# Shared-key attention: units of two heads with 256 queries in place of one head with 512

### What does this kernel compute?

```python
def _L1_attn_ref(x, Wq, bq, Wk, bk, Wv, bv, Wo, bo):   # x: (1, 2048, 128), after a layer norm
    D_MODEL, H, DK, DV = (128, 16, 64, 64)
    B, S, _ = x.shape
    q = (x @ Wq + bq).reshape(B, S, H, DK)
    k = x @ Wk + bk
    v = x @ Wv + bv
    scores = jnp.einsum('bshd,btd->bhst', q, k) / np.sqrt(DK).astype(x.dtype)
    w = jax.nn.softmax(scores, axis=-1)
    out = jnp.einsum('bhst,btd->bshd', w, v).reshape(B, S, H * DV)
    return out @ Wo + bo
x = L0_attn_x
...
x = x + _L1_attn_ref(_layernorm(x, axis=-1), L1_attn_Wq, ...)
...
```

### What was edited?

A unit becomes two heads with 256 queries each, kept side by side in the 512 columns (HEAD[0] and HEAD[1]); there are still 64 units. The queries are made, rounded and split in two pieces. In the values matmuls the two halves of the rows are now the two heads and no longer even and odd key tiles: 32 matmuls of 256 columns in place of 16 of 512. The denominators come from two matmuls with a matrix of ones, which puts each head's sum in all 64 rows of its values; VectorE inverts 128 x 256 numbers and scales the values with them before the output projection. The projection takes both heads in its 128 rows: two matmuls of 128 columns in place of four, with the output weights loaded once, two heads to a block. VectorE then adds 128 x 256 numbers to x in one instruction. TensorE's projection moves from the end of the third round into the fourth, ahead of the transposed maxima. VectorE's second addition moves from the third round to the fourth, behind the split maximum.

```diff
@@ -1322,10 +1322,13 @@
                     nc.vector.tensor_tensor(rows_, ps[:, 1, :].rearrange("p (t c) -> p t c", c=C), rows_, ALU.add).then_inc(f_added, 1)
 
 
-def shared_attention_stage(nc, stage, ps, x, xnT, const, wq, bq, WoD, k_hl, k_uh, V):
-
-    UNITS = GROUPS * HEADS
+def shared_attention_stage(nc, stage, ps, x, xnT, const, wq, bq, WoP, k_hl, k_uh, V):
+
+    PAIRS = HEADS // 2
+    HQ = QG // 2
+    UNITS = NT // HQ * PAIRS
     QW = QG * P
+    HEAD = (slice(0, HQ * P), slice(HQ * P, QW))
     RING = NT
     ST, MX, OB, XB = 0, 2, 6, 7
     DVE_TILES = (3, 6, 9, 12, 15)
@@ -1343,11 +1346,11 @@
         q_ml = [sb(f"q_ml{n}", [P, QW], F16) for n in range(4)]
         pT = [sb(f"pT{n}", [P, QW], F32) for n in range(RING)]
         acc = {who: [sb(f"acc_{who}{n}", [P, QW], F32) for n in range(2)] for who in ("pool", "dve")}
-        oT = [sb(f"oT{n}", [P, QW], F32) for n in range(2)]
+        oT = [sb(f"oT{n}", [P, HQ * P], F32) for n in range(2)]
+        ones = sb("ones", [P, HD], F32)
         negm = [sb(f"negm{n}", [P, QG], F32) for n in range(2)]
         m2 = [sb(f"m2{n}", [P, QG, 2], F16) for n in range(2)]
-        den, rden = sb("den", [P, QG], F32), sb("rden", [P, QG], F32)
-        den_summed = sem("den_summed")
+        rden = sb("rden", [P, HQ * P], F32)
         unit = sb("unit", [P, 1], F32)
 
         cleared = sem("cleared")
@@ -1357,8 +1360,8 @@
         st_ready, probs_ready, pv_done = sem("st_ready"), sem("probs_ready"), sem("pv_done")
         added = {who: sem(f"added_{who}") for who in ("pool", "dve")}
         merged, o_out = sem("merged"), sem("o_out")
-        den_ready, rden_ready, y_ready, y_added = sem("den_ready"), sem("rden_ready"), sem("y_ready"), sem("y_added")
-        CLEARED = 5
+        den_ready, rden_ready, o_scaled, y_ready, y_added = sem("den_ready"), sem("rden_ready"), sem("o_scaled"), sem("y_ready"), sem("y_added")
+        CLEARED = 6
 
         def is_unit(u):
             return 0 <= u < UNITS
@@ -1369,11 +1372,13 @@
         def _(pe):
             def queries(u):
 
-                g, h = divmod(u, HEADS)
+                g, pair = divmod(u, PAIRS)
                 wait(pe, y_added, u - 3)
                 wait(pe, q_low, u)
-                nc.tensor.matmul(ps[:, XB, :], wq[:, h].rearrange("p a e -> p (a e)"), xnT[:, g * QW:(g + 1) * QW],
-                                 start=True, stop=True).then_inc(q_made, 1)
+                for a in range(2):
+                    mm = nc.tensor.matmul(ps[:, XB, HEAD[a]], wq[:, 2 * pair + a].rearrange("p a e -> p (a e)"),
+                                          xnT[:, g * HQ * P:(g + 1) * HQ * P], start=True, stop=True)
+                mm.then_inc(q_made, 1)
 
             def for_maximum(u, m):
 
@@ -1412,9 +1417,9 @@
                     wait(pe, o_out, u)
                 pe.wait_ge(probs_ready, NT * u + 4 * r + 4)
                 for kt in range(4 * r, 4 * r + 4):
-                    a = kt % 2
-                    mm = nc.tensor.matmul(ps[a * HD:(a + 1) * HD, OB, :], V[:, kt, :], pT[kt % RING][:],
-                                          start=(kt < 2), stop=(kt >= NT - 2))
+                    for a in range(2):
+                        mm = nc.tensor.matmul(ps[a * HD:(a + 1) * HD, OB, HEAD[0]], V[:, kt, :], pT[kt % RING][:, HEAD[a]],
+                                              start=(kt == 0), stop=(kt == NT - 1))
                 mm.then_inc(pv_done, 1)
 
             def denominator(u):
@@ -1422,16 +1427,15 @@
                 pe.wait_ge(merged, u + 1)
                 if is_unit(u + 3):
                     pe.wait_ge(q_low, u + 4)
-                for m in range(QG):
-                    mm = nc.tensor.transpose(ps[:, XB, m * P:(m + 1) * P], acc["dve"][u % 2][:, m * P:(m + 1) * P], const["ident"][:])
+                for a in range(2):
+                    mm = nc.tensor.matmul(ps[a * HD:(a + 1) * HD, XB, HEAD[0]], ones[:], acc["dve"][u % 2][:, HEAD[a]], start=True, stop=True)
                 mm.then_inc(den_ready, 1)
 
             def output(u):
 
-                pe.wait_ge(o_out, u + 1)
-                pe.wait_ge(rden_ready, u + 1)
-                for m in range(QG):
-                    mm = nc.tensor.matmul(ps[:, XB, m * P:(m + 1) * P], oT[u % 2][:, m * P:(m + 1) * P], WoD[:, 1 + u % HEADS, :],
+                pe.wait_ge(o_scaled, u + 1)
+                for m in range(HQ):
+                    mm = nc.tensor.matmul(ps[:, XB, m * P:(m + 1) * P], oT[u % 2][:, m * P:(m + 1) * P], WoP[:, u % PAIRS, :],
                                           start=True, stop=True)
                 mm.then_inc(y_ready, 1)
 
@@ -1451,6 +1455,8 @@
                         values(u, r - 1)
                     elif r == 0 and is_unit(u - 1):
                         values(u - 1, 3)
+                    if r == 3 and is_unit(u - 1):
+                        output(u - 1)
                     if r == 3 and is_unit(u + 1):
                         turn_maximum(u + 1)
                     if is_unit(u):
@@ -1464,15 +1470,15 @@
                         queries(u + 2)
                     if r == 1 and is_unit(u - 1):
                         denominator(u - 1)
-                    if r == 2 and is_unit(u - 1):
-                        output(u - 1)
 
         @block.scalar
         def _(act):
             def high(u):
 
                 act.wait_ge(q_made, u + 1)
-                nc.scalar.activation(q_hh[u % 4][:], ps[:, XB, :], ACT.Identity, bias=bq[:, u % HEADS, :]).then_inc(q_hi, 1)
+                for a in range(2):
+                    op = nc.scalar.activation(q_hh[u % 4][:, HEAD[a]], ps[:, XB, HEAD[a]], ACT.Identity, bias=bq[:, 2 * (u % PAIRS) + a, :])
+                op.then_inc(q_hi, 1)
 
             def maximum_row(u):
 
@@ -1492,7 +1498,7 @@
 
                 act.wait_ge(pv_done, 4 * u + 4)
                 wait(act, y_ready, u - 1)
-                nc.scalar.activation(oT[u % 2][:], ps[:, OB, :], ACT.Copy).then_inc(o_out, 1)
+                nc.scalar.activation(oT[u % 2][:], ps[:, OB, HEAD[0]], ACT.Copy).then_inc(o_out, 1)
 
             act.wait_ge(cleared, CLEARED)
             high(0)
@@ -1533,8 +1539,11 @@
             def low(u):
 
                 dve.wait_ge(q_hi, u + 1)
-                nc.vector.scalar_tensor_tensor(out=q_ml[u % 4][HD:P, :], in0=ps[HD:P, XB, :], scalar=bq[HD:P, u % HEADS, :],
-                                               in1=q_hh[u % 4][HD:P, :], op0=ALU.add, op1=ALU.subtract).then_inc(q_low, 1)
+                for a in range(2):
+                    op = nc.vector.scalar_tensor_tensor(out=q_ml[u % 4][HD:P, HEAD[a]], in0=ps[HD:P, XB, HEAD[a]],
+                                                        scalar=bq[HD:P, 2 * (u % PAIRS) + a, :],
+                                                        in1=q_hh[u % 4][HD:P, HEAD[a]], op0=ALU.add, op1=ALU.subtract)
+                op.then_inc(q_low, 1)
 
             def add(u, n):
 
@@ -1558,20 +1567,18 @@
             def invert(u):
 
                 dve.wait_ge(den_ready, u + 1)
+                wait(dve, o_scaled, u)
+                nc.vector.reciprocal(rden[:], ps[:, XB, HEAD[0]]).then_inc(rden_ready, 1)
+                dve.wait_ge(rden_ready, u + 1)
+                dve.wait_ge(o_out, u + 1)
+                nc.vector.tensor_tensor(oT[u % 2][:], oT[u % 2][:], rden[:], ALU.mult).then_inc(o_scaled, 1)
+
+            def output(u):
+
+                rows = x[:, HQ * (u // PAIRS):HQ * (u // PAIRS) + HQ, :]
+                dve.wait_ge(y_ready, u + 1)
                 wait(dve, y_added, u)
-                nc.vector.tensor_reduce(den[:], ps[:, XB, :].rearrange("p (m n) -> p m n", n=P), AX_X, ALU.add).then_inc(den_summed, 1)
-                dve.wait_ge(den_summed, u + 1)
-                nc.vector.reciprocal(rden[:], den[:]).then_inc(rden_ready, 1)
-
-            def output(u):
-
-                dve.wait_ge(y_ready, u + 1)
-                dve.wait_ge(rden_ready, u + 1)
-                for m in range(QG):
-                    t = QG * (u // HEADS) + m
-                    op = nc.vector.scalar_tensor_tensor(out=x[:, t, :], in0=ps[:, XB, m * P:(m + 1) * P], scalar=rden[:, m:m + 1],
-                                                        in1=x[:, t, :], op0=ALU.mult, op1=ALU.add)
-                op.then_inc(y_added, 1)
+                nc.vector.tensor_tensor(rows, ps[:, XB, HEAD[0]].rearrange("p (t c) -> p t c", c=C), rows, ALU.add).then_inc(y_added, 1)
 
             dve.wait_ge(cleared, CLEARED)
             low(0)
@@ -1592,14 +1599,17 @@
                         invert(u - 1)
                     if r == 3 and is_unit(u + 1):
                         split_maximum(u + 1)
-                    if r > 0 and is_unit(u):
-                        add(u, r - 1)
+                    if r == 1 and is_unit(u):
+                        add(u, 0)
+                    if r == 3 and is_unit(u):
+                        add(u, 1)
+                        add(u, 2)
                     if r == 3 and is_unit(u - 1):
```

(10 more changed lines are left out.)

### What did one profiled run look like?

One profiled execution on the slowest core, in us unless ns is written; L12 is line 12 of the kernel. 1 busy time (PEld: TensorE's weight loads), 2 busy tenths in 40 slices (PEclk: granted clock), 3 DMA queues, 4 the chain that ended last, 5 costly groups with the idle time before them and its releaser, 6 DMA issues. The chain is left out here.

```text
span 3121.6 us, 51289 instructions
## 1 busy us (share of the span) xinstructions
PE 2814.0 (90%) x18112; PEld 1340.0 (43%) x18112; DVE 2299.7 (74%) x3127; ACT 1755.9 (56%) x3613; POOL 2076.0 (67%) x1557
## 2 busy tenths in 40 slices
PE   3889988998899868788759999999999999999899
PEld 2444544454444435545523333333333333333476
DVE  4777677766777489579567787777777777777677
ACT  3556665566656558468325555555555555555587
POOL 4788888888888767357236666666666666666442
PEclk8999999999999989899869999999999999999899
DMA  4000000000000031011000000000000000000100
GB/s 89 1 1 1 1 1 1 1 1 1 1 1 1 1 76 32 22 33 32 22 0 1 1 1 1 1 1 1 1 1 1 1 1 1 1 1 1 29 22 21
DMA packets 45826, 31.76 MB, mean 10 GB/s; under 512 B 24654, under 2 KB 38528, under 8 KB 45568
## 3 DMA queue, kind: packets, MB, share of 16 engines
q1 hardware_dynamic: 45568, 28.43, 4.0%
HBM read 17.94 MB, written 1.05 MB: 6 GB/s over the span
## 5 line engine op out<-in xcount | busy, mean ns | idle before, releaser
L1616 POOL TENSOR_TENSOR at_acc_pool<-at_acc_pool,at_pT 128x512 f32<-128x512 f32 x576 | 769.2, 1335 | 384.5 <-ACT at_pT L1489 365.2
L1489 ACT ACTIVATE at_pT<-ps 128x512 f32<-128x512 f32 x1024 | 555.9, 595 | 449.2 <-PE ps L1407 449.2
L627 POOL TENSOR_TENSOR at_acc<-at_acc,at_pT 128x512 f32<-128x512 f32 (+3 forms) x512 | 625.7, 1222 | 144.2 <-ACT at_pT L400 87.4
L1521 DVE TENSOR_REDUCE at_negm<-ps 128x1 f32<-128x2048 f32 x256 | 586.6, 2291 | 138.8 <-PE ps L1388 134.6
L1416 PE MATMUL ps<-at_pT,V 128*64 128x512 f32 x2048 | 495.9, 605 | 0.7 <-ACT at_pT L1489 0.7
L400 ACT ACTIVATE at_pT<-ps 128x512 f32<-128x512 f32 (+3 forms) x640 | 307.3, 533 | 248.1 <-PE ps L241 176.1
L499 DVE TENSOR_REDUCE at_negm<-ps 128x1 f32<-128x128 f32 (+15 forms) x256 | 325.3, 1281 | 106.5 <-PE ps L276 106.4
L1406 PE MATMUL ps<-at_q_hh,k_hl 128*128 128x512 f16 x1024 | 392.3, 383 | 0.6 <-ACT at_pT L1489 0.6
L1407 PE MATMUL ps<-at_q_ml,k_uh 128*128 128x512 f16 x1024 | 389.1, 380 | 0.0
L259 PE MATMUL ps<-at_pT,at_V 128*64 128x512 f32 (+3 forms) x1280 | 284.9, 548 | 0.6 <-ACT at_pT L400 0.6
L274 PE MATMUL ps<-at_k_hh,at_q_hl 128*128 128x512 f16 (+3 forms) x640 | 161.1, 350 | 83.3 <-DVE at_negm L499 82.2
(11 more groups left out here) (252 smaller groups left out, 5648.1 us busy)
## 6 DMA issues: line engine op xcount, KB each, us to landing
loc_vs<-loc_v SPq DMA_DIRECT2D x64, 128.0 KB, 2.3
moe_w<-L_ffn_w SPq DMA_DIRECT2D x16, 256.0 KB, 3.1
loc_wqkv<-L_ffn_wqkv SPq DMA_DIRECT2D x3, 768.0 KB
wo<-L_attn_wo SPq DMA_DIRECT2D x2, 512.0 KB
wq<-L_attn_Wq SPq DMA_DIRECT2D x2, 512.0 KB, 9.0
WoD<-L_attn_Wo SPq DMA_DIRECT2D x2, 512.0 KB, 6.3
out<-x SPq DMA_DIRECT2D x4, 256.0 KB, 2.3
loc_h<-xf SPq DMA_DIRECT2D x8, 127.0 KB
```

Source lines behind the costliest of these rows:

```text
L627: pool.tensor_tensor(mine[:, cols], first[:, cols], pT[(s + kt) % RING][:, cols], ALU.add).then_inc(added, 1)
L1489: nc.scalar.activation(pT[kt % RING][:], ps[:, ST + kt % 2, :], ACT.Exp).then_inc(probs_ready, 1)
L1521: nc.vector.tensor_reduce(negm[u % 2][:, m:m + 1], ps[:, MX:MX + 4, :].rearrange("p b n -> p (b n)"), AX_X, ALU.max, negate=True).then_inc ...
L1616: pool.tensor_tensor(mine[:], first[:], pT[b][:], ALU.add).then_inc(added["pool"], 1)
```

### What were the times without the change?

| | before |
|---|---|
| median of three runs | 3116.86 us (3116.61 to 3124.87) |
| the profiled execution | 3123.32 us, its span 3121.6 us |
| TensorE busy, share of the span | 2814.0 us, 90% |
| VectorE | 2299.7 us, 74% |
| GpSimd | 2076.0 us, 67% |
| ScalarE | 1755.9 us, 56% |

### What was expected?

TensorE's streamed columns were taken to bound the stage: -0.43 (projection) + 0.05 (denominators) + 0.04 (values) = -0.34 us a unit, times 64 = -22 us, giving 3095. With waits at new places it expected 3097 us, between 3084 and 3130.

### Faster or slower?

About level: a run takes 0.43% less time than it did.

| | before | after |
|---|---|---|
| median of five runs | 3116.86 us (3116.33 to 3124.87) | 3105.49 us (3103.64 to 3107.62) |
| ratio, 95% interval | | 0.9957, 0.9945 to 0.997 |
| profiled execution, its span | 3123.32, 3121.6 us | 3106.52, 3104.6 us |
| VectorE busy, share of the span | 2299.7 us, 74% | 2408.5 us, 78% |
| ScalarE busy | 1755.9 us | 1756.5 us |

What follows compares the result with a forecast made beforehand.

Steps and rivals of the forecast that it cites:

- only TensorE's columns count: Inside the shared-key stage TensorE, busy 800.00 of 800 us, sets the time, so the columns it streams are what counts.
- The halved projection: TensorE's output projection in each unit: four f32 records in place of eight, about 0.11 us each, saving 0.43 us.
- The denominators: In each unit, two 256-column matmuls with ones take about 0.55 us against 0.49 for four transposes, a loss of 0.05.
- The values: Values bursts, 16 records for 8: 0.01 us a burst allowed; weight loads not hidden would give 3156 us; slower 0.20.
- its fifth of free time: VectorE in the stage, busy 631.58 of 800 us: moved additions, smaller copies and shorter output stay off the path.
- The sum: Per unit: -0.43 + 0.05 + 0.04 = -0.34 us, times 64 = -22 us: 3095, with waits 3097 us.

### Why was the prediction right, and where its terms were off?

**The cause.** The kernel is 11.4 us faster (3116.86 to 3105.49 us) because TensorE, which has no idle time in the 800 us read inside this stage, streams half as many columns for the output projection. With the projection put back to four matmuls in the changed kernel, and nothing else, it took 3138.3 us. In the traces halving is worth 0.44 us in each of 64 units, 28 us. Two costs take back nearly half of that: the projection's new place (0.10 us a unit, 6 us) and the denominators by matmuls with ones (0.10 us a unit, 6 us). The values and queries add some 0.04 us. The sum is -0.44 + 0.10 + 0.10 + 0.04 = -0.20 us, against 20.10 - 19.91 = 0.19 us measured from one unit's queries to the next.

**What bounds the stage.** The forecast said that only TensorE's columns count. TensorE was busy for 800.00 of 800 us before and after, at a granted clock of 1.00, the level of 2.4 GHz. So TensorE's program did set the time. But its columns were not all that counted in it: with the same columns streamed, the projection cost 0.10 us more at another place.

**The halved projection** was forecast to save 0.43 us a unit, four records of 0.11. It saves 0.44 at a given place. But the forecast took the place for free. In the old program the projection follows matmuls of the maxima and precedes scores; in the new one it stands between the values and the transposed maxima, and there the same eight records take 1.09 us in place of 0.99. Moving the projection alone in the kernel before made it slower by 0.22% (3126.7 beside 3119.5 us). This is the largest term that the sum lacked. The step is on the way out: from the projection's last record the first score started after 0.11 us, the first transpose of the maxima after 0.21. Whether the halved projection could have kept its old place was not run. In the changed kernel's trace the scaled values are ready at 2012.30 us, and TensorE passes the old place at 2012.33, so there would be next to no slack.

**The denominators** were forecast to lose 0.05 us and lost 0.10: 0.59 us for two matmuls of 256 columns side by side, against 0.49 for four transposes. The forecast had 0.55, so the way of working was right and the loss twice the size. With the transposes back the step took 0.49 us, and the kernel 3098.9 us.

**The values** were named as the danger: twice the weight loads, perhaps not hidden, and 3156 us. It did not come. A burst takes 1.88 us on average where it took 1.87, as forecast; its 16 weight loads are over 1.49 us after its start. The Trainium skill, "TensorE: Matmul & The Clock Gate", section "Back-to-back issue gap", gives two figures for 512 columns: about 131 ns a matmul in a stream with weight loads, and, for an isolated one, the columns over 2.4, in ns, plus 2.5, about 216 ns. The f16 scores here, a stream with weight loads at a granted clock of 1.00, start 0.22 us apart (2003.05 and 2003.27 us). So the measurement agrees with the second figure and not with the first, and the second is the one to plan this kernel by.

**VectorE** was judged off the path as long as its fifth of free time holds, and the moved addition with it. The outcome bears this out, but the reasoning had a hole: it counted VectorE's output as shorter and did not price the inversion of 128 x 256 numbers, 1.75 us where inverting 128 x 4 took 0.18. VectorE rose from 79% to 88% busy in the stage. The moved addition is what keeps it off the path: with the addition back at its old place the kernel took 3168.1 us, TensorE waiting 0.90 us in a unit for the split maxima. With the addition at that old place but an inversion of only 128 x 4 numbers it took 3105.8 us. And the same move alone in the kernel before changed nothing (3119.0 beside 3118.1 us). So the move brings no gain of its own; without it the kernel was 51 us slower than the one before. The Trainium skill, "VectorE: DVE Perf Modes", section "First, the fixed hardware budget", describes the reciprocal as an iterative divide with a repeat count of 8. The trace agrees in kind, though no run here shows the count: 1747 ns for 256 numbers a row, beside 425 ns for the multiplication of as many.

**The sum** was -0.34 us a unit and is -0.19. Of the 0.15 us between them, 0.10 is the place and 0.05 the denominators. The forecast of 3097 us was 8.5 us too low, inside its range of 3084 to 3130, with the right direction. That the second addition had been moved in the same edit kept the unpriced inversion from turning the direction; the forecast had not seen that it would.

### What carries over to other kernels?

Where TensorE has no idle time, price each burst by the way to the next start, and price it at the place where it will stand: the same eight records took 0.99 or 1.09 us depending on what followed them. A division that moves from a few numbers per row to a whole tile can cost far more than the other passes over the tile (here 1.75 us beside 0.43), so ask what stands behind it on the same engine and who waits for that. An edit that is worth nothing alone may still be the condition for the rest: here the moved addition was worth 0 us in the old program and 63 us in the new.

### What did the hardware show beside this?

VectorE's additions of two tiles in SBUF took 901 ns on average before (192 of them) and 1218 ns after, with the same shapes. In one unit of the changed kernel two additions that follow each other last 2.56 us, where one alone can take 0.69. GpSimd was at its own additions for the first part of that time; the third of these and the second of VectorE's are shown by themselves too:

```profile
2015.05 2.56 DVE L1559 TENSOR_TENSOR at_acc_dve<-at_acc_dve,at_pT 128x512 f32<-128x512 f32 x2
2016.91 0.69 DVE L1559 TENSOR_TENSOR at_acc_dve<-at_acc_dve,at_pT 128x512 f32<-128x512 f32 x1
2012.14 4.12 POOL L1626 TENSOR_TENSOR at_acc_pool<-at_acc_pool,at_pT 128x512 f32<-128x512 f32 x3 [1.57 <-ACT at_pT L1495]
2014.98 1.28 POOL L1626 TENSOR_TENSOR at_acc_pool<-at_acc_pool,at_pT 128x512 f32<-128x512 f32 x1
```

The Trainium skill, "SBUF — State Buffer", section "SBUF: two separate sides", says that a VectorE instruction with two SBUF inputs and a GpSimd instruction that reads SBUF exclude each other for a whole instruction. The times fit it: VectorE's first addition starts at 2015.05, inside GpSimd's third, which ends at 2016.26. The second starts at 2016.91, 0.65 us after that end, and takes 0.69. No run here took GpSimd's additions away, so it is not shown. What is measured is that an addition's length goes with the moment at which it falls. The move alone, in the kernel before, raised the mean in the stretch from 892 to 1096 ns, at no cost in time there. Moving TensorE's projection alone, with VectorE's order untouched, raised it to 1231 ns.
